# Softmax probabilities: turned by TensorE in float32, or split to float16 halves and turned by DMA

**Profiler page.** One profiled execution on the slowest core, in us unless ns is written; L12 is line 12 of the kernel. 1 busy time (PEld: TensorE's weight loads), 2 busy tenths in 40 slices (PEclk: granted clock), 3 DMA queues, 4 the chain that ended last, 5 costly groups with the idle time before them and its releaser, 6 DMA issues.

```text
span 770.5 us, 14516 instructions
## 1 busy us (share of the span) xinstructions
PE 724.3 (94%) x4570; PEld 443.5 (58%) x4570; DVE 618.0 (80%) x1433; ACT 594.8 (77%) x1360; POOL 556.6 (72%) x443
## 2 busy tenths in 40 slices
PE   5799999999989899999999999999999999998977
PEld 4265565666536566666645666666645666665533
DVE  2868998999788999898837999888806999886446
ACT  3669998999748889898827889888817889886446
POOL 1268999899777878888655979888745979884004
PEclk8889999999999999999999999999999999999999
DMA  7544444244203222223202322222202322220001
GB/s 247 151 123 110 110 112 114 65 100 108 83 0 83 56 55 57 56 56 83 56 28 69 69 57 55 56 55 56 56 28 68 70 56 56 56 56 1 1 0 55
DMA packets 32137, 53.38 MB, mean 69 GB/s; under 512 B 5312, under 2 KB 8896, under 8 KB 32064
## 3 DMA queue, kind: packets, MB, share of 16 engines
q1 hardware_dynamic: 32064, 52.48, 26.3%
HBM read 16.81 MB, written 2.10 MB: 25 GB/s over the span
## 4 chain that ended last, share of the span: by engine, by line
PE 77%; DVE 14%; ACT 4%; issue 3%; DMA 1%; SPq 0%; POOLq 0%; POOL 0%; DVEq 0%; ACTq 0%
PE t_bank L1210 15%; PE q_bank L1210 15%; PE k_bank L1210 14%; PE ctx_bank L1210 12%; PE s_bank L1210 11%; PE t_bank L1272 7%; DVE pT_split L939 2%; DVE s_bank L946 2%; DVE turned L906 2%; PE t_bank L1232 1%; DVE prob L931 1%; DVE h_split L898 1%; PE t_bank L1238 1%; DMA pT_split<-in_wmod 1%; DVE w_split L874 1%
## 5 line engine op out<-in xcount | busy, mean ns | idle before, releaser
L566 POOL TENSOR_TENSOR rotated<-rotated,turned 128x512 f32<-128x512 f32 x126 | 180.5, 1433 | 9.9
L563 POOL TENSOR_TENSOR rotated<-swapped,cos_sin 128x512 f32<-128x512 f32 x126 | 161.1, 1278 | 33.2 <-DMA swapped<-biased 33.0
L939 DVE SCALAR_TENSOR_TENSOR pT_split<-t_bank,pT_split 128x512 f16<-128x512 f32 (+1 forms) x192 | 109.6, 597 | 34.6 <-ACT pT_split L675 34.2
L695 ACT ACTIVATE s_bank<-s_bank,neg_max 128x512 f32<-128x512 f32 (+3 forms) x256 | 129.2, 507 | 4.6 <-DVE neg_max L946 4.6
L675 ACT ACTIVATE pT_split<-t_bank 128x512 f16<-128x512 f32 (+1 forms) x192 | 94.2, 523 | 41.2 <-PE t_bank L1272 39.4
L946 DVE CUSTOM_DVE_ANT_0 s_bank<-s_bank,mask 128x512 f32<-128x512 f32 (+3 forms) x256 | 120.1, 513 | 1.0 <-PE s_bank L1210 1.0
L583 POOL TENSOR_TENSOR k_split<-rotated,k_split 128x512 f16<-128x512 f32 x63 | 73.3, 1164 | 59.7 <-ACT k_split L689 58.7
L1210 PE MATMUL s_bank<-k_split,q_split 128*128 128x512 f16 (+3 forms) x768 | 114.8, 299 | 0.2 <-DVE k_split L920 0.2
L1210 PE MATMUL ctx_bank<-pT_split,v_split 128*128 128x512 f16 (+3 forms) x768 | 114.8, 299 | 0.0
L1210 PE MATMUL q_bank<-h_split,w_split 128*128 128x512 f16 x384 | 97.2, 391 | 11.6 <-DVE turned L906 4.5
L1272 PE MATMUL t_bank<-ident,prob 128*128 128x128 f32 x640 | 93.5, 274 | 12.5 <-DVE pT_split L939 4.7
(11 more groups left out here) (167 smaller groups left out, 1198.7 us busy)
## 6 DMA issues: line engine op xcount, KB each, us to landing
swapped<-biased SPq DMA_DIRECT2D x256, 128.0 KB, 2.3
residual<-in_wqkvT SPq DMA_DIRECT2D x6, 512.0 KB, 6.8
arena<-in_wqkvT SPq DMA_DIRECT2D x5, 512.0 KB, 7.1
scratch<-in_woT SPq DMA_DIRECT2D x4, 512.0 KB, 4.4
residual<-in_xT SPq DMA_DIRECT2D x4, 512.0 KB, 3.9
out_T<-residual SPq DMA_DIRECT2D x8, 256.0 KB, 2.4
x_in<-in_xT SPq DMA_DIRECT2D x3, 512.0 KB, 4.0
arena<-in_wmod SPq DMA_DIRECT2D x1, 1024.0 KB, 5.9
```

The costliest lines, as they stand in the source:

```text
L563: nc.gpsimd.tensor_tensor(rotated[:, i], swapped[:, i], cos_sin[:, 1], ALU.mult).then_inc(rope_sin, 1)
L566: nc.gpsimd.tensor_tensor(rotated[:, i], rotated[:, i], turned[:, i], ALU.add).then_inc(rope_done, 1)
L695: nc.scalar.activation(s_flat[:, o:o + w], s_flat[:, o:o + w], ACT.Exp, bias=neg_max[:, j % 2, qt:qt + 1], scale=-1.0, accum_out=row_sum[: ...
L939: nc.vector.scalar_tensor_tensor(out=lo, in0=bank[:, 0:t_width(use)], scalar=P_SCALE, in1=hi, op0=ALU.mult, op1=ALU.subtract).then_inc(t_f ...
```

**Timings so far.**

| | before |
|---|---|
| time, median of 3 | 774.92 us |
| profiled execution: its own time | 772.29 us |
| profiled execution: span | 770.5 us |
| TensorE busy | 724.3 us (94%) |
| VectorE busy | 618.0 us (80%) |
| ScalarE busy | 594.8 us (77%) |
| GpSimd busy | 556.6 us (72%) |
| chain that ended last | PE 77%, DVE 14%, ACT 4% |

**Computes.**

```python
# B=4 batches, S=512 tokens, D=256, H=16 heads of HD=128, causal
h = layernorm(x) * (1 + ca) + sa                      # ca, sa ... from silu(c) @ wmod
q, k, v = heads(h @ Wq.T + bq), heads(h @ Wk.T + bk), heads(h @ Wv.T + bv)
q, k = apply_rope(q), apply_rope(k)
scores = einsum('bhqd,bhkd->bhqk', q, k) / sqrt(HD)
scores = where(causal, scores, finfo.min)
weights = softmax(scores)                             # this is "prob"
context = einsum('bhqk,bhkd->bhqd', weights, v)
x = x + ga * (merge(context) @ Wo.T + bo)
h = layernorm(x) * (1 + cb) + sb
x = x + gb * (rms_norm(relu(h @ w1.T) ** 2) @ w2.T)   # w1, w2 ternary in groups of 64
```

**Modification.** The high part of each probability tile is written by ScalarE straight from s_bank, scaled by 1024 over the row sum, as float16; the low part is written by VectorE from s_bank and the high part. Both go into one array, `prob_split`, which a single DMA transpose of 128x2560 float16 per head (both halves of all four tiles, 20 blocks of 128x128) turns into `pT_split`. The 10 TensorE transposes and the two splits out of t_bank go. The row sums are scaled by 1/1024 before the reciprocal, in one more small instruction. The product with the values reads the turned tiles with a strided operand; the first 128 columns of the context have three matmuls of their own, so that a head takes 15 matmuls over the same columns instead of 12. VectorE takes the maxima of all banks ahead of the norm steps, and probabilities ahead of the context's low part; ScalarE splits k behind the exponentials of the second bank, in all steps.

```diff
-T_OFF = {0: 0, 1: 512, 3: 896, 2: 1024}
-T_USES = [(0,), (1, 3), (2,)]
+P_OFF = {1: 0, 0: 256, 2: 384, 3: 768}
+P_ORDER = [qt for tiles in S_BANKS for qt in tiles]
...
+        prob_split = prob[:, :, :].bitcast(F16).rearrange("p s (t n) -> p s t n", t=2)
...
+            def turn_probs(n):                       # SyncE, after the swaps of q and k of step n
+                head = head_normalised(n)            # n - 3
+                sp.wait_ge(p_lo, tiles_split(head, QT))
+                if head > 1:
+                    sp.wait_ge(ctx_psum, head - 1)
+                sp.dma_start_transpose(out=pT_split[:, head % 2].rearrange("p t (a n) -> p (t a) n", n=P),
+                                       in_=prob_split[:, head % 2].rearrange("p t n -> p (t n)"))\
+                    .then_inc(pT_landed[head % 2], 16)
...
-            def scale_wide(n, slot):
+            def probs_high(n):                       # ScalarE
+                head = head_normalised(n)
+                act.wait_ge(rcp_done, head + 1)
+                if head > 1:
+                    act.wait_ge(pT_landed[head % 2], landed(head - 2))
+                for qt in P_ORDER:
+                    o, to, w = S_OFF[qt], P_OFF[qt], P * (qt + 1)
+                    nc.scalar.activation(prob_split[:, head % 2, 0, to:to + w], s_flat[:, o:o + w], ACT.Copy,
+                                         scale=row_rcp[:, head % 2, qt:qt + 1]).then_inc(p_hi, 1)
...
-                    for use in range(2 if normalise else 0):
-                        turned_high(n, j, use, uses)
                     if project:
                         evacuate(n, 1, k_psum, k_swap, h_lead + j, first and j == 0)
-                    if split and not filling(n):
+                    if score:
+                        exponentials(n, j, 0)
+                    if score:
+                        value_high(n, j, uses)
+                    if score:
+                        exponentials(n, j, 1)
+                    if split:
                         split_rotated(n, 1, k_split, o)
+                    if score:
+                        exponentials(n, j, 2)
...
-            def scale_probs(n, slot):
-            def turned_low(n, j, use, uses):
+            def probs_low(n):                        # VectorE
+                head = head_normalised(n)
+                for qt, tiles in zip(P_ORDER, (1, 3, 3, 4)):
+                    o, to, w = S_OFF[qt], P_OFF[qt], P * (qt + 1)
+                    dve.wait_ge(p_hi, tiles_split(head, tiles))
+                    hi, lo = (prob_split[:, head % 2, part, to:to + w] for part in range(2))
+                    nc.vector.scalar_tensor_tensor(out=lo, in0=s_flat[:, o:o + w], scalar=row_rcp[:, head % 2, qt:qt + 1],
+                                                   in1=hi, op0=ALU.mult, op1=ALU.subtract).then_inc(p_lo, 1)
...
-            def turn_probs(n, j, use, uses):         # TensorE
-                        last = nc.tensor.transpose(bank[:, o:o + P], prob[:, (j + 1) % 2, of:of + P], ident[:, :])
...
             def apply_values(n, j, split):
+                head = n - 4
+                pe.wait_ge(pT_landed[head % 2], landed(head))
...
+                product(ctx_bank[:, 0:P], three(values(0), lambda part: pT_split[:, head % 2, part, P_OFF[0]:P_OFF[0] + P]))
                 for kt in range(QT):
-                    w = (QT - kt) * P
-                    last = product(ctx_bank[:, kt * P:S], parts, start=kt == 0, stop=kt == QT - 1)
+                    to = ctx_bank[:, max(kt, 1) * P:S]
+                    if kt < QT - 1:
+                        to = to.rearrange("p (a n) -> p a n", n=P)
+                    last = product(to, three(values(kt), turned_tiles(kt)), start=kt == 0, stop=kt == QT - 1)
```

More of the change, by code:

```diff
@@ L63 @@
 S_BANKS = [(3,), (2, 0), (1,)]
-NARROW_TILES = [qt for tiles in S_BANKS[1:] for qt in tiles]
-WIDE = S_BANKS[0][0]
-T_OFF = {0: 0, 1: 512, 3: 896, 2: 1024}
-T_USES = [(0,), (1, 3), (2,)]
+P_OFF = {1: 0, 0: 256, 2: 384, 3: 768}
+P_ORDER = [qt for tiles in S_BANKS for qt in tiles]
 def adaln_block(nc, xT, wqkvT, bqkv, woT, bvT, bo, wfc, wproj, cT, wmod, rope, out):
@@ L198, in adaln_block @@
         rope_sin, rope_done, qk_hi, q_lo, k_lo = map(sem, ("rope_sin", "rope_done", "qk_hi", "q_lo", "k_lo"))
-        s_psum, max_done, exp_done, rcp_done, wide_done, prob_done = map(
-            sem, ("s_psum", "max_done", "exp_done", "rcp_done", "wide_done", "prob_done"))
-        pT_hi = sem("pT_hi")
+        s_psum, max_done, exp_done, sum_scaled, rcp_done, p_hi, p_lo = map(
+            sem, ("s_psum", "max_done", "exp_done", "sum_scaled", "rcp_done", "p_hi", "p_lo"))
+        pT_landed = [sem("pT_landed_even"), sem("pT_landed_odd")]
         v_hi, ctx_psum, ctx_hi, ctx_free = map(sem, ("v_hi", "ctx_psum", "ctx_hi", "ctx_free"))
@@ L373, in filling @@
             return n in (2, 3)
[L375 to L379, removed]
         def value_pair(b, h_lead, h_lag, j):
@@ L387, in low_pending, with head_normalised, tiles_split, landed @@
             return not first and (j > 0 or h_lag > 0)
+        def head_normalised(n):
+            return n - 3
+        def tiles_split(head, tiles):
+            return head * QT + tiles
+        def landed(head):
+            return 16 * (head // 2 + 1)
         def runs(first, drain, j):
@@ L470, in quad @@
                         swap_halves(n, 1, k_swap, first and j == 0)
+                    if runs(first, drain, j)[3]:
+                        turn_probs(n)
                     if n == 0:
@@ L667, in ctx_high @@
                 nc.scalar.activation(ctx_split[:, 0, h], ctx_bank[:, :], ACT.Copy, scale=CTX_UNSCALE).then_inc(ctx_hi, 1)
[L669 to L676, removed]
             def value_high(n, j, uses):
@@ L712, in quad @@
                     if normalise:
-                        scale_wide(n, 1 - j % 2)
+                        probs_high(n)
                     if project:
                         evacuate(n, 0, q_psum, q_swap, h_lead + j, first and j == 0)
+                    if chunk_split(s):
+                        hidden_high(s - 1, ffn[1], hidden_place(ffn[1], s - 1))
+                    if split and not (first and j < 3):
+                        act.wait_ge(s_psum, n * 3 - 6)
                     if split:
[L717 to L720, removed]
+                        split_rotated(n, 0, q_split, o)
                     for norm, piece in norm_pieces(g, j):
@@ L737, in quad @@
                     if chunk_split(s):
[L738 to L741, removed]
                         square_hidden(s - 1, ffn[1], ffn_sq if s > 1 else ffn_acc)
[L743 to L751, removed]
                     if value:
@@ L761, in quad @@
                         root_mean_square(ffn[1], uses)
-            def scale_wide(n, slot):
[L765 to L768, removed]
+            def probs_high(n):
[7 more added lines that the diff above has]
+                                         scale=row_rcp[:, head % 2, qt:qt + 1]).then_inc(p_hi, 1)
             def hidden_high(c, b, to):
@@ L816, in out_product @@
                     act.wait_ge(rope_done, 2 * (H + J))
+                    act.wait_ge(pT_landed[H % 2], landed(H))
                     for k in range(PIECES):
@@ L920, in first_low, with invert_sums @@
                 nc.vector.tensor_tensor(to[:, 0, 1], rotated[:, i], to[:, 0, 0], ALU.subtract).then_inc(low, 1)
-            def invert_sums(n, slot):
-                dve.wait_ge(exp_done, n * 4 - 8)
-                nc.vector.reciprocal(row_rcp[:, slot], row_sum[:, slot]).then_inc(rcp_done, 1)
-            def scale_probs(n, slot):
[L928 to L932, removed]
-            def turned_low(n, j, use, uses):
[L936 to L940, removed]
+            def invert_sums(n):
+                head = head_normalised(n)
+                dve.wait_ge(exp_done, tiles_split(head, QT))
+                nc.vector.tensor_scalar(row_rcp[:, head % 2], row_sum[:, head % 2], 1.0 / P_SCALE, None, ALU.mult).then_inc(sum_scaled, 1)
+                dve.wait_ge(sum_scaled, head + 1)
+                nc.vector.reciprocal(row_rcp[:, head % 2], row_rcp[:, head % 2]).then_inc(rcp_done, 1)
+            def probs_low(n):
+                head = head_normalised(n)
+                for qt, tiles in zip(P_ORDER, (1, 3, 3, 4)):
[4 more added lines that the diff above has]
+                                                   in1=hi, op0=ALU.mult, op1=ALU.subtract).then_inc(p_lo, 1)
             def row_maxima(n, j, bank):
@@ L966, in quad @@
                     if normalise:
[L967 to L970, removed]
+                        invert_sums(n)
+                        probs_low(n)
                     s = part_step(ffn, j)
@@ L975, in quad @@
                         rotate_first(0)
-                    if project and not filling(n):
+                    if project:
                         times_cos(n, 0, q_swap, q_cos, h_lead + j, first and j == 0)
[L978 to L984, removed]
```

(39 more changed lines are left out.)

**Outcome.** The edit cost 2.2% of the run time.

The kernel after takes 790.78 us (median of 4 runs, 789.82 to 792.81); beside it the kernel before took 774.59 us. The ratio is 1.0222, with a 95% interval of 1.0185 to 1.026: slower by 16 us, 2.2%, clear of no change, while the interval reaches down to 1.9%.

The account below looks back on a forecast made before the run. The prediction took TensorE to bound the middle of the span, with VectorE, GpSimd and ScalarE as next limits. Savings per window summed to 40 us over six windows, so 775 - 40 = 735 us, range 698 to 800.

Parts of the forecast that it names:

- TensorE bounds the middle of the span and is relieved of 93.5 us of transposes: TensorE, 99.7 of 100 us busy in one window, loses 640 transposes, 93.5 us busy, 1.46 us a head; not all comes out.
- VectorE loses 190.8 us, gets about 110 us of low parts and a small instruction more: 75 us are saved: On VectorE, turned lows and narrow scaling go, new lows over 1280 columns come: about 75 us saved, 1.2 us a head.
- The loop from scores over maxima, exponentials and both new splits back to a free bank becomes longer: The dependence loop from scores back to a free bank was said to become longer than before; no size given.
- ScalarE: little changes: ScalarE loses 94.2 us of turned highs and its wide scaling, and writes 1280 columns of highs instead.
- GpSimd: nothing taken away: GpSimd, 88 of 100 us busy in the window from 600 us, keeps all its work and becomes a next limit.
- The transfer is hidden: The DMA transpose of 655 KB a head takes 12 us at worst, some 5 if overlapped, within about 10 us available.
- the strongest way to the slower side: A DMA transpose of say 13 us a head paces steps and delays SyncE's swaps: about 965 us; slower had chance 0.32.
- 3 to 6 us out of a window where other engines are near 90, 8 to 10 where they are near 75: Time taken out of each 100 us window, by how busy the other engines are: 40 us over six such windows.

**Why the prediction was wrong.**

The prediction was 735 us, 40 us faster; measured were 790.8 us, 16 us slower than before. The main cause of the measured outcome, slower where faster was forecast, is the one small instruction that the change adds: VectorE's scaling of the row sums by 1/1024 ahead of the reciprocal. It took 702 ns in the mean because 60 of the 64 scalings waited for the instruction that GpSimd was running, on the loop that paces the kernel. With the same scaling written into PSUM it took 158 ns and the kernel 770.1 us, 0.6% faster than before instead of 2.2% slower; with the scaling left out, 763.9 us.

That is not the whole distance to the forecast. Of the 56 us between 735 and 790.8, the scaling's wait was 20.7 us. A second cause was worth 22.2 us more: VectorE stood idle until ScalarE had made the first high part of each head, and filling that wait with other work took the kernel from 770.1 to 747.9 us. The last 13 us were not explained by a run.

The Trainium skill, in "SBUF — State Buffer", section "Who interferes with whom", says that GpSimd's SBUF ports are VectorE's second pair, that a `tensor_scalar` in its two-port mode contends for it, and that whichever comes second is fully blocked. The trace agrees: each of the 60 scalings that met a running GpSimd instruction ended within 0.03 us of its end, and the other 4 took 156 to 170 ns. The Trainium skill, in "VectorE: DVE Perf Modes", section "Why PSUM operands drop a tier", says that any operand in PSUM keeps an instruction out of that mode. The run with the scaling in PSUM agrees: 158 ns against 702.

Point by point:

- **TensorE bounds the middle of the span and is relieved of 93.5 us of transposes.** The relief was overrated. The 93.5 us are the time in which a transpose ran, and for 37 us of it another matmul ran as well: without the transposes, the instructions in the trace of the kernel before keep TensorE busy for 667.7 us of 724.3, so 56.6 us could come out (the ends of matmuls are modelled in the trace). That alone would still have covered the 40 us of the forecast. Its busy time fell by 48 us, and its idle time rose from 46 to 112 us (span less busy time), 62.7 us of that waiting for the low parts of the probabilities before it could write scores. Matmuls that the change does not touch also took longer, scores 126.7 us for 114.8, in a span whose mean granted clock was 0.963 for 0.983; what made them longer was not tested.
- **VectorE loses 190.8 us, gets about 110 us of low parts and a small instruction more: 75 us are saved.** This is the step that failed. VectorE's busy time fell by 17.5 us. The low parts took 127.8 us: they come in 256 pieces where the turned ones came in 192, and one of 128x512 took 750 ns where it took 685. The small instruction, for which that sum leaves about 6 us (190.8 - 110 - 75), took 44.9 us. No row stood behind its term. The nearest row of before by size is the reciprocal on the same 128x4 numbers, 172 ns, and by it the term would have been 11 us: a reciprocal is no measure for a `tensor_scalar` with both operands in SBUF.
- **The loop from scores over maxima, exponentials and both new splits back to a free bank becomes longer.** The mechanism was right and had no term in the sum, and this is the second step that failed. Before, VectorE could scale three tiles as soon as the reciprocal was there, while ScalarE scaled the fourth. After, VectorE's first low part needs ScalarE's first high part, and it stood idle 54.8 us for it. Filling that wait with the context's low part, in the kernel with the scaling in PSUM, took the time from 770.1 to 747.9 us.
- **ScalarE: little changes. GpSimd: nothing taken away.** Right for ScalarE, whose busy time went from 594.8 to 581.6 us. GpSimd ran the same 443 instructions, but they took 20 us less: its sum of the two rotation products went from 1,433 to 1,268 ns in the mean. Why was not tested.
- **The transfer is hidden.** Right. It landed in 5.0 us, nobody waited for it, and with half of each transpose left out the kernel still took 794.6 us. It was also named as the strongest way to the slower side, with 965 us; the slower side came from VectorE instead. So it was luck that the range, 698 to 800 us, held the measured time: nothing in the sum led there.
- **3 to 6 us out of a window where other engines are near 90, 8 to 10 where they are near 75.** This read the limits as busy shares of engines. After the change no engine was over 93 of 100 us busy in any window of 100 us, and the kernel was slower: what bound it was the order of dependent instructions on VectorE. With both repairs (the scaling in PSUM and VectorE's wait filled), at 747.9 us, the gain is 27 us of the 40. What holds the other 13 us was not tested; there the chain that ended last runs 37% through GpSimd.

The change also moved ScalarE's high part of k behind the exponentials. That late split, which made GpSimd wait 117.8 us where it waited 58.7 before, looks like a cause and is none: with the split put back ahead of the exponentials, the kernel gained 8.6 us with the slow scaling (782.2 us) and 0.3 us with the scaling in PSUM (769.8 for 770.1). The move acted by shifting GpSimd's instructions against the scaling, whose mean went from 702 to 441 ns.

**What to carry to other kernels.**

When an instruction is added, price it by a row of the same operation with its operands in the same memories, not by one of the same size, and ask what runs on GpSimd beside it: four numbers a partition cost 0.16 us or 1.2 us. When a value is made in two passes on two engines, look for what the second engine can do in the first pass's time, since 0.68 us put there was worth 22 us over 64 heads. And when the engine that is full is relieved, write down the loop of dependences through the others before counting its idle time as gain, and count as relief only the time in which nothing else ran on it: here 56.6 us of 93.5.

**What the runs showed of the hardware.**

- The VectorE `tensor_scalar` on 128x4 with input and output in SBUF waited for GpSimd's running instruction, a `tensor_tensor` (60 of 64 ended 23 to 29 ns after it, at most 1,211 ns long); with GpSimd idle it took 156 to 170 ns, and with its output in PSUM 158 ns in the mean. The reciprocal between SBUF operands behind it did not wait: 177 to 179 ns in all 64 cases, 44 of them while one GpSimd instruction ran from before its start to after its end.
- A DMA transpose of 128x2560 float16 within SBUF (655 KB) lands in 5.0 us and one of half the size in 3.5 us (medians), so 10 blocks of 128x128 more cost 1.5 us. Its 64 transfers raised the packets from 32,137 to 198,020, most under 512 B, and the swaps on the same queue still landed in 2.4 us, for 2.3 before.
- The strided form of the context's product, 15 matmuls instead of 12 over the same columns, took 115.3 us for 114.8.
